# Segment-sum walk of a GNN layer: store waits on TensorE instead of VectorE, and VectorE's preparation reordered, one group further ahead

**Profiler page.** The page is one execution under the profiler, slowest core; times in us unless marked ns, Lnnn a source line. Parts: engine busy times, 40 slices in busy tenths (PEclk is TensorE's granted clock), DMA queues, the critical chain, the costliest instruction groups (busy, mean ns, idle before and its releaser), DMA issues. The chain is left out here.

```text
span 2477.3 us, 57288 instructions
## 1 busy us (share of the span) xinstructions
PE 1781.2 (72%) x9897; PEld 1396.2 (56%) x9926; DVE 1830.1 (74%) x7665; ACT 1288.8 (52%) x4815; POOL 1380.2 (56%) x1409
## 2 busy tenths in 40 slices
PE   4436888885489999888999524565666666549998
PEld 3324555554266666666666524454555455449997
DVE  6587888886799899998889314566666666638777
ACT  1101222221378888888879445555555433018888
POOL 1077877788236555655556678888888651001111
PEclk8666666666689899999899656778888878755555
DMA  6846555554445555555555323344555542239998
GB/s 228 348 74 127 114 116 121 115 106 67 98 122 168 159 162 162 164 167 163 156 156 166 108 70 77 92 107 115 123 132 131 123 110 76 68 117 296 308 303 271
DMA packets 335946, 364.71 MB, mean 147 GB/s; under 512 B 101289, under 2 KB 242935, under 8 KB 333895
## 3 DMA queue, kind: packets, MB, share of 16 engines
q1 hardware_dynamic: 228855, 259.98, 34.8%
q0 software_dynamic: 52928, 63.19, 13.4%
q10 hardware_dynamic: 53904, 39.21, 5.3%
HBM read 205.02 MB, written 157.16 MB: 146 GB/s over the span
## 5 line engine op out<-in xcount | busy, mean ns | idle before, releaser
L1350 POOL DMA_INDIRECT rec<-up_edge_s,up_put x392 | 402.4, 1027 | 338.4 <-issue 245.3
L1647 POOL DMA_INDIRECT l_raw<-node_msg,l_raw x392 | 383.9, 979 | 113.0 <-issue 99.3
L1758 PE MATMUL ps_sum<-l_msgs,l_hots 128*128 x392 | 124.5, 455 | 305.0 <-DVE l_hots L1685 304.8
L1809 ACT ACTIVATE l_msgs<-l_raw,l_inv_len 128x193 f32<-128x193 f32 x392 | 146.5, 445 | 279.6 <-POOL l_inv_len L1655 150.0
L410 POOL DMA_INDIRECT sum<-l_combined,l_put x144 | 251.7, 1748 | 55.6 <-issue 49.2
L1758 PEld LDWEIGHTS ps_sum<-l_msgs,l_hots 128*128 128x128 f32 x392 | 85.5, 253 | 338.1 <-issue 338.0
L399 POOL DMA_INDIRECT l_taken<-child_proj,l_take x148 | 156.3, 1056 | 158.6 <-DVE l_take L878 113.7
L380 PE MATMUL ps_sum<-l_taken,l_marks 128*128 128x128 bf16 x1080 | 108.9, 291 | 117.6 <-DMA l_taken<-child_proj,l_take 117.6
L1960 PE MATMUL ps_sum<-we_s,out_edge_t 65*128 65x128 f32 x784 | 187.0, 420 | 0.3 <-DVE out_o_s L1899 0.3
L1960 PEld LDWEIGHTS ps_sum<-we_s,out_edge_t 65*128 65x128 f32 x784 | 177.4, 330 | 1.9 <-DVE out_o_s L1899 1.7
L380 PEld LDWEIGHTS ps_sum<-l_taken,l_marks 128*128 128x128 bf16 x1080 | 101.8, 136 | 125.3 <-issue 114.9
(11 more groups left out here) (298 smaller groups left out, 5313.0 us busy)
## 6 DMA issues: line engine op xcount, KB each, us to landing
sum<-l_sums SPq DMA_DIRECT2D x392, 97.0 KB
out_s_s<-sum SPq DMA_DIRECT2D x98, 388.0 KB, 5.0
node_msg<-up_msg_s SPq DMA_DIRECT2D x98, 258.0 KB
sum<-zeros_big ACTq DMA_DIRECT2D x14, 1792.0 KB, 9.5
up_x_s<-in_x SPq DMA_DIRECT2D x98, 256.0 KB, 2.9
up_s_s<-sum SPq DMA_DIRECT2D x98, 256.0 KB
out<-out_res_s SPq DMA_DIRECT2D x98, 256.0 KB, 3.7
up_edge_s<-in_edges SPq DMA_DIRECT2D x98, 132.0 KB, 3.1
```

The source lines that it names most:

```text
L1350: nc.gpsimd.indirect_dma_start(rec[:, :], bass.IndirectOffsetOnAxis(ap=put[:, u.c4, k:k + 1], axis=0), edge_s[:, u.c4, k * RW:(k + 1) * RW ...
L1647: nc.gpsimd.indirect_dma_start(raw[:, u.c, k, 0:TW], None, node_msg[:, :], bass.IndirectOffsetOnAxis(ap=raw[:, u.c, k, TW + EC:TW + EC + 1 ...
L1758: nc.tensor.matmul(step_banks[c][:, 0:MW], hots[:, h % 2, c, :], msgs[:, bass.ds(slots[c], MW)], start=True, stop=True).then_inc(step_done, 1)
L1809: nc.scalar.activation(msgs[:, (u.c * G + k) * MW:(u.c * G + k) * MW + TW + EC], raw[:, u.c, k, 0:TW + EC], ACT.Copy, scale=inv_len[:, u.c ...
```

**Old kernel.**

| what | before |
|---|---|
| median of 3 runs | 2481.09 us (2469.47 to 2485.84) |
| profiled execution's own time; its span | 2479.14 us; 2477.3 us |
| walk: first matmul to last sum | 1453.8 to 2189.2 us |
| bucket stores issued | 1477.4 to 2208.9 us |
| busy in the walk's 1440 to 2200 us | PE 438.8, DVE 464.1, ACT 340.2, POOL 476.1 us |
| granted TensorE clock, mean of the span | 0.75 |

**Task.**

```python
h = jnp.maximum(_layernorm(x, axis=-1), 0.0)
row, col = src, dst                       # dst is sorted, dense at low nodes
msg = jnp.concatenate([h[row], edge_attr_64], axis=1)
msg = l2_normalize(msg, axis=1)
sums = jax.ops.segment_sum(msg, col, num_segments=n_nodes)
counts = jax.ops.segment_sum(jnp.ones(...), col, num_segments=n_nodes)
agg = sums / jnp.maximum(counts, 1.0)[:, None]
out = agg @ W.T + b
x = x + l2_normalize(out, axis=1)
```

**Patch.** Three things move. The register loads of the store counts and the waits for the stores go from VectorE's end of every odd group to TensorE's end of the same group's matmuls. In VectorE's group `g`, the four comparisons for group `g + 1` now come after the sums of steps 0 to 3 (they came after steps 3 to 6). And the register load, the scan with its wait for messages, and the subtraction, which were for group `g + 1` at steps 0, 1 and 2, are now for group `g + 2` at steps 3, 5 and 6; a second group is prepared ahead of the loop. The number of sums, comparisons, matmuls and stores and the size of every buffer stay the same.

```diff
--- before.py
+++ after.py
@@ -1706,28 +1706,21 @@
                 relate(0, 0)
                 for part in range(HALF // PIECE):
                     hot(0, 0, part)
-
-                def group(g, h, last=False):
-
-                    refill, buckets = h % 2 == 1 and not last and not (isinstance(g, int) and g == 1), []
+                fill(1, 1, tiles_by(1))
+                relate(1, 1)
+
+                def group(g, h, left=GROUPS):
+
                     for c in range(HALF):
                         sum_step(g, h, c)
-                        if not last:
-                            if c == 0:
-                                tiles = tiles_by(g + 1)
-                            if c == 1:
-                                fill(g + 1, 1 - h % 2, tiles)
-                            if c == 2:
-                                relate(g + 1, 1 - h % 2)
-                            if 3 <= c < 3 + HALF // PIECE:
-                                hot(g + 1, 1 - h % 2, c - 3)
-                        if refill and 3 <= c < 3 + G:
-                            buckets.append(dve.value_load(stores_due[:, bass.ds(g - 2, 1), c - 3], min_val=16,
-                                                          max_val=16 * (TILES // G + 1)))
-                    for c, count in enumerate(buckets):
-                        dve.wait_ge(bucket_out[c], count)
-                    if buckets:
-                        dve.nop(nofuse=True)
+                        if left > 1 and c < HALF // PIECE:
+                            hot(g + 1, 1 - h % 2, c)
+                        if left > 2 and c == 3:
+                            tiles = tiles_by(g + 2)
+                        if left > 2 and c == 5:
+                            fill(g + 2, h % 2, tiles)
+                        if left > 2 and c == 6:
+                            relate(g + 2, h % 2)
 
                 for h in range(TURN_GROUPS):
                     group(h, h)
@@ -1735,7 +1728,7 @@
                     for h in range(TURN_GROUPS):
                         group(n * TURN_GROUPS + h, h)
                 for g in range(GROUPS // TURN_GROUPS * TURN_GROUPS, GROUPS):
-                    group(g, g, g == GROUPS - 1)
+                    group(g, g, GROUPS - g)
 
             @block.tensor
             def _(pe):
@@ -1749,7 +1742,8 @@
                 def turn(n, groups):
                     now = slots_of(n * TURN_GROUPS)
                     for h in range(groups):
-                        g, slots = n * TURN_GROUPS + h, now
+                        g, slots, buckets = n * TURN_GROUPS + h, now, []
+                        refill = h % 2 == 1 and due(g - 1) and (not isinstance(g, int) or g + 1 < GROUPS)
                         for c in range(HALF):
                             if c % PIECE == 0:
                                 pe.wait_ge(hot_ready, g * (HALF // PIECE) + (c // PIECE + 1))
@@ -1760,6 +1754,13 @@
                                              start=True, stop=True).then_inc(step_done, 1)
                             if c == 3 and h + 1 < groups:
                                 now = slots_of(g + 1)
+                            if refill and 3 < c < 4 + G:
+                                buckets.append(pe.value_load(stores_due[:, bass.ds(g - 2, 1), c - G], min_val=16,
+                                                             max_val=16 * (TILES // G + 1)))
+                        for c, count in enumerate(buckets):
+                            pe.wait_ge(bucket_out[c], count)
+                        if buckets:
+                            pe.nop(nofuse=True)
 
                 turn(0, TURN_GROUPS)
                 with pe.Fori(1, GROUPS // TURN_GROUPS) as n:
```

**After the run.** The edit hardly moved the run time (-0.36%).

| what | before | after |
|---|---|---|
| median of 16 runs | 2481.25 us (2469.47 to 2488.82) | 2471.62 us (2459.85 to 2477.88) |
| ratio to before | | 0.9964, 95% interval 0.9949 to 0.9979 |
| profiled execution's own span | 2477.3 us | 2461.8 us |
| first scaled message to last bucket store issued | 763.3 us | 757.2 us |
| last store to the end | 268.7 us | 268.7 us |

The interval stands for 5 to 13 us. The two traces show 6.1 us of the 9.6 inside the walk; the rest lies within that interval and no trace shows where it is. The two profiled executions are 15.5 us apart, but 9.4 us of that were there before the walk: its first message is scaled at 1445.3 us in the kernel before and at 1435.9 us after, and the change touches nothing that runs earlier.

A forecast was written before the change was run, and what follows sets the result against it. The prediction took SyncE's chain of stores to bound the walk's second half. A gain of 6 to 17 us, much of it taken away by a lag of some 7 us, gave 5 to 10 us less: 2474 us, range 2450 to 2491.

The forecast's parts named there:

- SyncE's chain of stores sets the pace of the second half: In the walk's second half, from 1797 us on, SyncE, not VectorE, sets the pace with a store every 1.5 us.
- The waits for stores are back-pressure and last as long at TensorE: VectorE's waits for stores, 23.7 us after 1930 us and 15.1 before, are mostly ring back-pressure and last as long on TensorE.
- What can be won lies before about 1800 us, 6 to 17 us: Before about 1800 us stores come more slowly, 44 in 80 us; feeding SyncE without gaps there wins 6 to 17 us.
- the prediction's sum has its 6: The 276 stores left at 1797 us, at 1.47 us each, take 406 us and end at 2203 us instead of 2209.
- The upper end of 17 us: The 276 stores left at 1797 us, at the undisturbed 1.43 us each, take 395 us and end at 2192 us.
- What makes the first part faster: Before about 1800 us: comparisons come earlier, TensorE starts the next group sooner, VectorE sheds register loads; no size for each.
- The scan two groups ahead makes the sums late by 7 us in the part that waits for messages: In the walk's first part, until near 1700 us, sums lag about a group more, some 7 us, taking much of the gain.
- The way to the slower side, SyncE running dry behind TensorE's holds and 2507 us: Saturated half: TensorE restarts late, VectorE's first bank about 1 us later in each of 48 group pairs; near 2507 us.

**Why the prediction was right, and which of its terms were not.**

The main cause of the outcome: VectorE got rid of four register loads in every second group of eight steps, and the gain ends where SyncE's instructions for the bucket stores become the limit. With the loads and waits alone moved to TensorE the kernel took 2458.07 us against 2473.63 (ratio 0.9926, interval 0.9897 to 0.9955). With the loads of SyncE's chain halved the whole change brought 42 us instead of 10 (2410.9 us for 2452.77). The waits for stores that moved with the loads had cost VectorE nothing before 2100 us. "Odd" is every second group; stores are numbered from 0 to 391.

The forecast of 2474 us, 5 to 10 us less, met 2471.62 us. It isn't the sum of its terms: 6 to 17 us less a lag of 7 would be between 1 us more and 10 us less. The limit that it named is right; that the middle came so close is in part luck, as the terms below show.

**SyncE's chain of stores sets the pace of the second half.** The prediction took this from the count of stores, and it held. In both kernels the chain comes to 28 stores in 41.4 us, 1.48 us for one, and stops improving. Gaps of 1.25, 1.25, 1.25 and 2.16 us between stores repeat with every turn of SyncE's loop of four stores. Two of its lines in the changed kernel's trace (SyncE's queue) show what fills it:

```profile
L1617 SPq TENSOR_LOAD <-step_plan x98: 302/436/607, 1410.4 to 2187.9; - x98
...
L1622 SPq TENSOR_LOAD <-step_plan x392: 253/258/303, 1411.1 to 2192.3; - x196
```

A store is 0.26 us of load, about 0.2 us of arithmetic and assertion, 0.34 us of issue, and semaphore steps. The turn of the loop, with a load of four slots of 0.44 us, adds 0.9 us to one store in four. The landing isn't what it waits for, since 70 stores went out in 80 us once SyncE made two loads and two waits for sums in place of four, where 55 did. The Trainium skill, in "Perfetto Trace Analysis", section "What 'DMA-bound' means", lists the sequencer that issues DMAs as a limit of its own beside the DMA engines, and says that its track is then solid with DMA slices. The trace here agrees with the limit, but not with the sign: the issues fill only 0.34 of the 1.48 us, and register work most of the rest.

**The waits for stores are back-pressure and last as long at TensorE.** Right of the changed kernel, wrong in its reading of the kernel before and in the length. The prediction took 23.7 us after 1930 us and 15.1 us before as VectorE's waits for stores. VectorE's wait instructions show none until 2100 us and some 9 us from there on; nearly all of the rest was the turn of VectorE's loop, 2.8 to 4.2 us without an instruction at each of ten turns. In the changed kernel TensorE waits for stores for 102.4 us after 1930 us by the profile and some 79 us by the wait instructions. That this is back-pressure of SyncE's chain is shown: with the chain's loads halved, all of TensorE's waits for stores took 0.05 us. The loop's turns went on in the changed kernel, so that what VectorE was freed of was the loads.

**What can be won lies before about 1800 us, 6 to 17 us.** Right in the total, 6.1 us in the two traces, but not in the place. By store 116, at 1798 us of the kernel before, the changed kernel was 2.2 us ahead; the prediction put no number on this stretch. The other 3.9 us came later, 3.5 of them before 1878 us, in the part where the prediction's sum has its 6: the kernel before took 42.2 us for 28 stores from number 112 to 140, 44.2 for the next, and only from number 168 on did it stay near 41.4. The 275 stores from number 116 on took 406.7 us in the changed kernel, as 1.47 us each had it. The upper end of 17 us rests on a misreading: 1.43 us was the mean of 15 gaps of which three were long, where almost four would be a fair share. The chain never ran at 1.43.

**What makes the first part faster.** Here the prediction's step was half wrong. It credited the earlier comparisons, an earlier start of TensorE, and the shed register loads, and sized none of them. Only the loads count. They held most odd groups at 7.4 to 7.6 us where even ones took 5.5. With the new order alone the kernel was slower, 2486.96 us (ratio 1.0047, interval 1.0026 to 1.0067), and with only the loads and waits moved, a group between numbers 32 and 48 took 6.19 us against 6.18 with the order changed too. TensorE was already ahead of VectorE, so that starting it earlier gave nothing: in an odd group of the kernel before its last matmul ended at 1752.6 us, and the last sum began at 1757.3 us. The four loads could have been priced from their own line: 0.5 us each, 2 us in an odd group. The Trainium skill's "Perfetto Trace Analysis", section "Sequencer Loop", says that a sequencer executes control instructions itself while it passes engine instructions to a queue; the trace agrees, with VectorE's units idle for 0.28 to 0.63 us beside each of three successive loads in an odd group at 1685 us.

**The scan two groups ahead makes the sums late by 7 us in the part that waits for messages.** Right in sign, too large: store 36 came 4.4 us later and store 72 2.6 us later. The cause is the order: with the order alone store 36 came 5.4 us later, with the loads and waits alone 0.4 us earlier. Whether it costs anything at the end is less sure. The trace with the loads moved but the old order ends its stores 4.4 us earlier than the changed kernel's, and the two ratios, 0.9926 (0.9897 to 0.9955) and 0.9964 (0.9949 to 0.9979), barely overlap; they were measured beside different sets of runs of the kernel before (medians 2473.63 and 2481.25 us). That the new order costs the changed kernel some 4 us is likely and not shown.

**The way to the slower side, SyncE running dry behind TensorE's holds and 2507 us, did not come.** VectorE does wait for TensorE's first bank after a hold, 66.7 us after 1930 us, but the chain takes 41.1 to 42.0 us for 28 stores from number 112 to the end, so it doesn't run dry. The 2507 us doesn't follow from its term either: 1 us in each of 48 pairs of groups is 48 us, and on 2474 us that is 2522.

**What to carry to other kernels.**

Look for the engine whose instructions follow one another without a gap, even if the busy column shows nothing: here SyncE, counted as idle, was the limit of half a stage, and a count of its DMA issues by stretches of time showed it. A register load in a loop has a price, about 0.5 us on the engine that makes it, and it is best put on an engine that is ahead. What it frees is worth only as much as the next limit allows, 10 us here and 42 us once that limit was eased. Before an idle time is called a wait, look at the wait instruction itself: the profile named stores for idle times that were the turn of a loop. Of two changes made together, ask which one carries the gain.

**What the runs showed of the hardware that I had not expected.**

A DMA issue from SyncE with a register address costs 0.34 us, yet a loop that does little else issued one only every 1.48 us. Loading one register value for each store, with its bounds assertion, was 0.5 us of that. Halving these loads brought 70 stores of 97 KB in 80 us for 55, and 54 us off the whole kernel.

The price of VectorE's register loads depends on what stands beside them. Between sums with comparisons they made an odd group 7.4 to 7.6 us; between sums without them, with one more load of the group's own among them, 7.6 to 8.4 us.

The turn of VectorE's loop has a price as well: 2.8 to 4.2 us from the branch to the next instruction at each of ten turns, some 34 us in the kernel before and as much in the changed one. No run here tries fewer turns, and no trace shows what the time goes into.
